# The residual of a mixture-of-experts layer added by VectorE at the end, in place of two identity passes on TensorE and ScalarE's copy

## Chip, cores, metric

One Trainium2 chip, all 8 cores, one launch. Each core computes 256 of the 2048 tokens and there is no exchange between cores. The metric is the device time of the slowest core in microseconds (us).

## What is computed

```
x = layernorm(x + linear_attention(x))            # x: 4 x 512 x 128, f32
rw = route(x)                                     # 64 experts, 8 per token, weights
out = x
for e in experts: out += rw[:, e] * down_e(silu(gate_e(x)) * up_e(x))   # inner width 88
out += shared_mlp(x)                              # inner width 176
return layernorm(out)
```

The `x` in the last sum, the attention part's normalised output, is the residual that this case is about.

## The kernel before

Each core first does the attention of its 256 tokens (two tiles of 128) and normalises. The result is transposed: `x1ts` holds it as 128 features by 256 tokens in f32, in SBUF. ScalarE rounds it to `x1th` (f32r, a form that TensorE takes in one pass) and VectorE writes the rest of it, `x1tl`. `x1th + x1tl` is `x1ts`.

The experts' weights stand in 23 units of two chunks of 128 hidden rows. For each unit TensorE computes gate and up (`gate_up(u)`), ScalarE the SiLU, VectorE the product (`product(u)`) and, but for unit 0, the product with the routing weights `rt` (`weigh(u)`), and TensorE the down projection. A gate or up chunk of units 2 and later is three passes of 256 columns (`split_product`, L797 to L799: upper weights by `x1th`, lower weights `wl` by `x1th`, upper weights by `x1tl`). GpSimd computes `wl` from the weights `wh` that ScalarE rounded. The down projection of units 0 to 10 takes the weights as f32 (`native_down`, L849, each matmul two passes in hardware), that of units 11 to 20 is split in three (`down`, L797 to L799 again). All of these add into one PSUM region, `outb`: 128 features by 256 tokens in bank 2. The last two units, 21 and 22, are computed the other way round, tokens by features (`whole_down`, L857), into `tail[0]` and `tail[1]` in banks 6 and 7.

Each engine's order is written out by hand, and semaphores join them. Three places matter here.

Before the first `native_down`, TensorE transposes the routing weights (L881) and then puts the residual into `outb` by two identity passes, L885 and L886, the first with `start=True`, which overwrites the region. The identity in f32r, `identr`, is written by ScalarE during the attention (L383, semaphore `s_idr`).

At the end, when the last `down` has counted `s_d`, ScalarE copies `outb` to `osb` in two halves (L454). TensorE, which has gone on with `whole_down(22, 0)`, waits for `s_osb` and transposes the half into `tail[0]` by a matmul with the identity (L917, `osb` is the stationary operand, so its weight load waits); the same for the other tile. VectorE then takes statistics of each `tail` (L478), aggregates, normalises (L490), and two transfers write the result.

Of the kernel before, what the change touches and what calls it, by code (L numbers as in the profile page):

```python
# [20 lines left out]
P = 128  # L21
OWN = BATCH * SEQ // CORES
TILES = OWN // P
# [15 lines left out]
UNITS = (SC + RC) // CPU  # L39
# [17 lines left out]
WHOLE = (UNITS - 2, UNITS - 1)  # L57
# [31 lines left out]
def build(nc, a_in, b_in, x_pre_in, const_in, pre_in, router_in, w_units, out):  # L89
    f32 = mybir.dt.float32  # L90
    f32r = mybir.dt.float32r
    ALU = mybir.AluOpType
    ACT = mybir.ActivationFunctionType
# [3 lines left out]
    with ctx:  # L97
        def sb(name, shape, dt=f32):
            return ctx.enter_context(nc.sbuf_tensor(name, shape, dt))

        def sem(name):
            return ctx.enter_context(nc.semaphore(name))
# [15 lines left out]
        ident = in_const[:, C_IDENT:C_IDENT + P]  # L118
# [36 lines left out]
        x1ts = sb("x1ts", [P, OWN])  # L155
        x1th = sb("x1th", [P, OWN], f32r)
        x1tl = sb("x1tl", [P, OWN], f32r)
        identr = sb("identr", [P, P], f32r)


        sfc = sb("sfc", [P, TILES * GROUPS, GE])
# [24 lines left out]
        osb = sb("osb", [P, OWN])  # L186
# [23 lines left out]
        def scratch(lo, width):  # L210
# [8 lines left out]
        outb = bank[2][:, 0:OWN]  # L219
# [17 lines left out]
        s_numt, s_ao, s_y = sem("s_numt"), sem("s_ao"), sem("s_y")  # L237
        s_bn, s_mv, s_std, s_rstd, s_x1 = sem("s_bn"), sem("s_mv"), sem("s_std"), sem("s_rstd"), sem("s_x1")
        s_warm = sem("s_warm")
        s_x1t, s_x1ts, s_x1h, s_x1l, s_idr = (sem("s_x1t"), sem("s_x1ts"), sem("s_x1h"), sem("s_x1l"),  # L240
                                              sem("s_idr"))
        s_lg, s_sig, s_route, s_rw = sem("s_lg"), sem("s_sig"), sem("s_route"), sem("s_rw")
        s_sc, s_sfc, s_best = sem("s_sc"), sem("s_sfc"), sem("s_best")
        s_gtake = sem("s_gtake")
# [3 lines left out]
        s_hhi, s_hlo, s_hlo_pool, s_d = sem("s_hhi"), sem("s_hlo"), sem("s_hlo_pool"), sem("s_d")  # L248
        s_osb, s_ot, s_yo, s_out = sem("s_osb"), sem("s_ot"), sem("s_yo"), sem("s_out")

        def hidden(u):

            if u in LATE:
                return hid[LATE.index(u)]
            return hid[u % HID] if u < NATIVE else ubk[u % U_BANKS][:, :]
# [68 lines left out]
        def _(act):  # L324
            S = nc.scalar
# [49 lines left out]
            def scores_copy(t):  # L375

                for g in (2, 3):
                    act.wait_ge(s_score, QUADS * t + g + 1)
                    S.activation(att[:, t, g, :], score[t][g][:, :], ACT.Copy).then_inc(s_att_act, 1)  # L379

            scores_copy(0)
            scores_copy(1)
            S.activation(identr[:, :], ident, ACT.Copy).then_inc(s_idr, 1)  # L383

            def reciprocals(t):
                act.wait_ge(s_rdt, t + 1)
# [62 lines left out]
                    split(u + 4)  # L449
            table(3, ACT.Sqrt)  # L450

            act.wait_ge(s_d, UNITS - len(WHOLE))
            for t in range(TILES):
                S.activation(osb[:, P * t:P * t + P], outb[:, P * t:P * t + P], ACT.Copy).then_inc(s_osb, 1)  # L454
            for t in range(TILES):
                deviation(1, t)
            for t in range(1, TILES):
# [4 lines left out]
        def _(dve):  # L462
            V = nc.vector
# [110 lines left out]
            def weigh(u):  # L574
                dve.wait_ge(s_p, u + 1)
                h = hidden(u).rearrange("p (c t) -> p c t", c=CPU)
                V.tensor_tensor(h, h, (rtb if u < NATIVE else rt[:, :]).unsqueeze(1).to_broadcast([P, CPU, OWN]), ALU.mult).then_inc(s_h, 1)  # L577
# [77 lines left out]
            product(UNITS - 1)  # L655
            weigh(UNITS - 1)


            for t in range(TILES):
                dve.wait_ge(s_ot, t + 1)  # L660
# [7 lines left out]
        def _(pe):  # L668
            mm = nc.tensor.matmul
# [75 lines left out]
            for g in range(QUADS):  # L745
                last = mm(dent[QW * g:QW * g + QW, :], same_head_of, prod[:, DW * g:DW * g + DW], start=True, stop=True,
                          skip_group_check=True)
# [94 lines left out]
            def native_down(u):  # L842

                if u < SC // CPU:
                    pe.wait_ge(s_p, u + 1)
                else:
                    pe.wait_ge(s_h, u + 1 - SC // CPU)
                for c in range(CPU):
                    last = mm(outb, raw[:, u % RAW_SLOTS, P * (2 * CPU + c):P * (2 * CPU + c) + P],  # L849
                              hidden(u)[:, OWN * c:OWN * c + OWN], start=False, stop=True, skip_group_check=True)  # L850
                last.then_inc(s_d, 1)

            def whole_down(u, t):
# [27 lines left out]
                last = transpose(rtb[:, P * t:P * t + P], rwd[:, t].rearrange("p e r -> p (e r)"), ident)  # L881
            last.then_inc(s_rtt, 1)

            pe.wait_ge(s_idr, 1)
            mm(outb, identr[:, :], x1th[:, :], start=True, stop=False, skip_group_check=True)  # L885
            mm(outb, identr[:, :], x1tl[:, :], start=False, stop=False, skip_group_check=True)  # L886
            native_down(0)
            gate_up(8)
            native_down(1)
            gate_up(9)  # L890
            native_down(2)
            native_down(3)
            gate_up(10)
# [95 lines left out]
```

## Time and profile before

| | |
|---|---|
| median of 3 runs | 79.72 us (79.60 to 79.75) |
| the profiled execution, slowest core | 79.73 us |
| its span on that core (core 6) | 78.1 us; the other cores 77.4 to 77.9 |
| granted TensorE clock, core 6 | 1.000 of full speed |
| TensorE busy | 71.6 us, 92% of the span |
| VectorE, ScalarE, GpSimd busy | 50.2, 46.8 and 38.7 us |
| TensorE's share of the chain that ended last | 89% |

The span is the time from the core's first to its last instruction. The chain that ended last is found by going back from the last instruction, at each step to what released it. In rows of a timeline the first number is the start in us from the span's start, the second the time in us, `x2` means that two instructions of a kind are merged, and brackets hold the idle time ahead and who ended it. PE is TensorE's matmul, PEld its weight load, DVE VectorE, ACT ScalarE, POOL GpSimd.

### The profile page before, as it was taken

Reading aid. Unit: us, or ns where it says so; the run is one execution under the profiler, and the core shown is the slowest. Engines: PE = TensorE matmul, PEld = TensorE weight load, DVE = VectorE, ACT = ScalarE, POOL = GpSimd, SP = SyncE. Lnnn points to the kernel's source line nnn. Section 1 sums busy time; section 2 is a strip of 40 time slices with the busy share of each in tenths; the row PEclk is TensorE's granted clock in tenths of the full one; section 3 lists DMA queues with packets and bytes.
Section 4 is the critical chain, followed back from the end, with each engine's and each line's share of the span. In section 5 each row is a group of like instructions: output and inputs, shape, how many; then the busy total and the mean of one; then the engine's idle time right before and its main releaser. Section 6 shows DMA issues by size and latency. Waiting matters only on the chain.

```text
span 78.1 us, 1896 instructions; the slowest of 8 cores (77.4 to 78.1 us)
## 1 busy us (share of the span) xinstructions
PE 71.6 (92%) x570; PEld 63.2 (81%) x570; DVE 50.2 (64%) x131; ACT 46.8 (60%) x92; POOL 38.7 (50%) x33
## 2 busy tenths in 40 slices
PE   2999999989899999999999999999999999999900
PEld 1358394765789999999999999999999999999700
DVE  0007376635536889979998054398988888596270
ACT  0737683586649887976306426777887755694230
POOL 5100014605702999999903673877789542424000
PEclk9999999999999999999999999999999999999999
DMA  0755999999999400006568898930000000000002
GB/s 0 211 158 100 331 303 230 308 309 288 272 316 328 170 0 0 0 0 171 142 152 263 198 264 231 263 142 0 8 0 0 0 8 0 0 0 8 0 0 67
DMA packets 4474, 10.24 MB, mean 131 GB/s; under 512 B 496, under 2 KB 1520, under 8 KB 4464
## 3 DMA queue, kind: packets, MB, share of 16 engines
q1 hardware_dynamic: 4320, 10.05, 44.9%
q8 instruction: 5, 0.08, 0.4%
q10 hardware_dynamic: 144, 0.07, 0.3%
q14 instruction: 5, 0.04, 0.1%
HBM read 9.98 MB, written 0.13 MB: 129 GB/s over the span
## 4 chain that ended last, share of the span: by engine, by line
PE 89%; DVE 3%; issue 3%; ACT 0%; DVEq 0%
PE psum L798 16%; PE psum L797 16%; PE psum L799 16%; PE psum L849 12%; PE psum L829 5%; PE psum L675 5%; PE psum L703 3%; PE psum L740 3%; PE psum L857 2%; PE psum L684 2%; PE psum L690 1%; PE psum L682 1%; PE psum L772 1%; PE psum L686 1%; DVE bns L478 1%
## 5 line engine op out<-in xcount | busy, mean ns | idle before, releaser
L307 POOL TENSOR_TENSOR wl<-raw,wh 128x512 fp32r<-128x512 f32 (+1 forms) x21 | 32.3, 1559 | 16.1 <-ACT wh L332 15.9
L797 PE MATMUL psum<-x1th,wh 128*128 128x256 f32 x84 | 25.1, 299 | 0.0
L798 PE MATMUL psum<-x1th,wl 128*128 128x256 f32 x84 | 23.7, 282 | 0.0
L799 PE MATMUL psum<-x1tl,wh 128*128 128x256 f32 x84 | 23.5, 280 | 0.0
L797 PEld LDWEIGHTS psum<-x1th,wh 128*128 128x128 f32 x84 | 15.9, 189 | 0.2
L798 PEld LDWEIGHTS psum<-x1th,wl 128*128 128x128 f32 x84 | 15.8, 188 | 0.2
L799 PEld LDWEIGHTS psum<-x1tl,wh 128*128 128x128 f32 x84 | 15.9, 189 | 0.0
L332 ACT ACTIVATE wh<-raw 128x512 fp32r<-128x512 f32 (+1 forms) x21 | 15.1, 729 | 0.0
L415 ACT ACTIVATE qx<-psum 128x512 f32<-128x512 f32 x12 | 7.2, 599 | 6.9 <-PE psum L799 6.5
L415 ACT ACTIVATE gates<-psum 128x512 f32<-128x512 f32 x11 | 6.6, 598 | 7.3 <-PE psum L799 4.4
L849 PE MATMUL psum<-att,raw 128*128 128x256 f32 x44 | 10.8, 378 | 0.0
L849 PEld LDWEIGHTS psum<-att,raw 128*128 128x128 f32 x44 | 7.8, 189 | 0.7
L301 POOL TENSOR_SCALAR_AFFINE_SELECT att<-att 128x512 f32<-128x512 f32 x4 | 2.4, 635 | 10.5 <-ACT att L379 10.5
L577 DVE TENSOR_TENSOR att<-att,psum 128x512 f32<-128x512 f32 x10 | 6.5, 678 | 0.6 <-ACT rt L425 0.6
L337 ACT ACT_TABLE_LOAD x4 | 5.1, 1283 | 2.3 <-POOL ones L295 2.2
L572 DVE TENSOR_TENSOR att<-psum,qx 128x512 f32<-128x512 f32 x8 | 5.5, 689 | 1.1 <-ACT qx L415 1.1
L675 PE MATMUL psum<-idle 128*128 128x512 bf16 x12 | 4.5, 503 | 1.5 <-DVE idle L515 1.5
L797 PE MATMUL psum<-hhi,wh 128*128 128x256 f32 x20 | 5.7, 286 | 0.0
L798 PE MATMUL psum<-hhi,wl 128*128 128x256 f32 x20 | 5.6, 282 | 0.0
L799 PE MATMUL psum<-hlo,wh 128*128 128x256 f32 x20 | 5.6, 282 | 0.0
L577 DVE TENSOR_TENSOR psum<-psum,rt 128x512 f32<-128x512 f32 x8 | 5.5, 689 | 0.0
L581 DVE TENSOR_TENSOR hlo<-psum,hhi 128x512 fp32r<-128x512 f32 x8 | 5.4, 681 | 0.0
(127 smaller groups left out, 109.6 us busy)
## 6 DMA issues: line engine op xcount, KB each, us to landing
raw<-w_units SPq DMA_DIRECT2D x23, 384.0 KB, 6.8
in_pre<-pre_in SPq DMA_DIRECT2D x1, 208.5 KB, 3.9
in_a<-a_in SPq DMA_DIRECT2D x1, 192.0 KB, 2.5
in_b<-b_in SPq DMA_DIRECT2D x1, 130.5 KB, 3.5
in_xpre<-x_pre_in SPq DMA_DIRECT2D x1, 128.0 KB, 3.4
in_const<-const_in SPq DMA_DIRECT2D x1, 128.0 KB, 3.6
in_router<-router_in SPq DMA_DIRECT2D x1, 128.0 KB, 4.2
out<-yo SPq DMA_DIRECT2D x1, 64.0 KB, 1.6
```

Source lines behind the costliest of these rows:

```text
L307: G.tensor_tensor(wl[:, u % W_SLOTS, 0:width(u)], raw[:, u % RAW_SLOTS, 0:width(u)], wh[:, u % W_SLOTS, 0:width(u)].bitcast(f32), ALU.subt ...
L332: S.activation(wh[:, u % W_SLOTS, 0:width(u)], raw[:, u % RAW_SLOTS, 0:width(u)], ACT.Copy)\
L337: S.activation(warm[:, n:n + 1], ones[:, 0:1], func).then_inc(s_warm, 1)
L415: S.activation(sil[u % SIL_SLOTS], gbk[u % G_BANKS][:, :], ACT.Silu).then_inc(s_silu, 1)
L572: V.tensor_tensor(hidden(u), ubk[u % U_BANKS][:, :], sil[u % SIL_SLOTS], ALU.mult).then_inc(s_p, 1)
L577: V.tensor_tensor(h, h, (rtb if u < NATIVE else rt[:, :]).unsqueeze(1).to_broadcast([P, CPU, OWN]), ALU.mult).then_inc(s_h, 1)
L581: V.tensor_tensor(hlo[:, u % H_SLOTS, :], hidden(u), hhi[:, u % H_SLOTS, :].bitcast(f32), ALU.subtract).then_inc(s_hlo, 1)
L675: mm(dst[:, :].rearrange("p (k c) -> p k c", k=4), idle[:, :], idle[:, :].unsqueeze(1).to_broadcast([P, 4, P]), start=True, stop=True, ski ...
L797: mm(dst, big, hi, start=start, stop=False, skip_group_check=True)
L798: mm(dst, small, hi, start=False, stop=False, skip_group_check=True)
L799: return mm(dst, big, lo, start=False, stop=stop, skip_group_check=True)
L849: last = mm(outb, raw[:, u % RAW_SLOTS, P * (2 * CPU + c):P * (2 * CPU + c) + P], hidden(u)[:, OWN * c:OWN * c + OWN], start=False, stop=T ...
```

## The change

`identr`, its copy on ScalarE, the semaphore `s_idr` and the two identity passes go. The first matmul of `native_down(0)` overwrites `outb` instead of adding to it. ScalarE's two copies of `outb` go, and VectorE writes `osb` as the sum of `outb` and `x1ts`, in two halves.

```diff
-            S.activation(identr[:, :], ident, ACT.Copy).then_inc(s_idr, 1)
...
-            act.wait_ge(s_d, UNITS - len(WHOLE))
-            for t in range(TILES):
-                S.activation(osb[:, P * t:P * t + P], outb[:, P * t:P * t + P], ACT.Copy).then_inc(s_osb, 1)
...
+            dve.wait_ge(s_d, UNITS - len(WHOLE))
+            for t in range(TILES):
+                own = slice(P * t, P * t + P)
+                V.tensor_tensor(osb[:, own], outb[:, own], x1ts[:, own], ALU.add).then_inc(s_osb, 1)
...
-                              hidden(u)[:, OWN * c:OWN * c + OWN], start=False, stop=True, skip_group_check=True)
+                              hidden(u)[:, OWN * c:OWN * c + OWN], start=(u == 0 and c == 0), stop=True,
+                              skip_group_check=True)
...
-            pe.wait_ge(s_idr, 1)
-            mm(outb, identr[:, :], x1th[:, :], start=True, stop=False, skip_group_check=True)
-            mm(outb, identr[:, :], x1tl[:, :], start=False, stop=False, skip_group_check=True)
```

TensorE's order from the last split pass of unit 7, before (line numbers are those of each kernel, so they differ by a few lines after the change):

```order
L797 MATMUL psum<-x1th,wh 128x256
L798 MATMUL psum<-x1th,wl 128x256
L799 MATMUL psum<-x1tl,wh 128x256
L881 MATMUL psum<-in_const,rwd 128x128 x2
L885 MATMUL psum<-x1th,identr 128x256
L886 MATMUL psum<-x1tl,identr 128x256
L849 MATMUL psum<-att,raw 128x256 x2
```

and after the change, where the transposes are followed by the first native down:

```order
L795 MATMUL psum<-x1th,wh 128x256
L796 MATMUL psum<-x1th,wl 128x256
L797 MATMUL psum<-x1tl,wh 128x256
L880 MATMUL psum<-in_const,rwd 128x128 x2
L847 MATMUL psum<-att,raw 128x256 x2
```

VectorE's order at the end, from `weigh(21)`, before:

```order
L577 TENSOR_TENSOR att<-att,rt 128x512
L572 TENSOR_TENSOR att<-psum,gates 128x512
L577 TENSOR_TENSOR att<-att,rt 128x512
L478 BN_STATS bns<-psum 128x6
L482 BN_AGGR mv<-bns 128x2
```

and after, with the two adds between `weigh(22)` and the statistics; the rest stands as it did:

```order
L571 TENSOR_TENSOR att<-att,rt 128x512
L566 TENSOR_TENSOR att<-psum,gates 128x512
L571 TENSOR_TENSOR att<-att,rt 128x512
L655 TENSOR_TENSOR osb<-psum,x1ts 128x128 x2
L472 BN_STATS bns<-psum 128x6
L476 BN_AGGR mv<-bns 128x2
```

## Rows read from the trace of the kernel before

**Rows 1.** The waits of TensorE: who waited for whom; total us, times, longest.

```profile
PE psum L675 <- DVE idle L515: 1.5, 1, 1.5
PE psum L772 <- DVE aot L474: 0.4, 1, 0.4
PE psum L829 <- DVE x1ts L496: 0.3, 1, 0.3
```

**Rows 2.** The chain that ended last, around the identity passes: start, us, what.

```profile
33.26 0.22 PE psum L881 x2
33.47 0.13 PE psum L885
33.60 0.12 PE psum L886
33.72 0.86 PE psum L849 x4
```

**Rows 3.** Timeline of VectorE, GpSimd and TensorE behind the identity passes.

```profile
34.12 1.28 DVE L577 TENSOR_TENSOR att<-att,psum 128x512 f32<-128x512 f32 x2 [0.56 <-ACT rt L425]
...
32.54 6.69 POOL L307 TENSOR_TENSOR wl<-raw,wh 128x512 fp32r<-128x512 f32 x4
...
35.84 1.03 PE L849 MATMUL psum<-att,raw 128*128 128x256 f32 x4
```

**Rows 4.** Timeline of the last microseconds.

```profile
69.74 1.42 POOL L312 TENSOR_TENSOR hlo<-att,hhi 128x512 fp32r<-128x512 f32 x1 [2.53 <-ACT hhi L421]
...
70.72 0.99 DVE L577 TENSOR_TENSOR att<-att,rt 128x512 f32<-128x512 f32 x1
...
72.24 0.28 PE L799 MATMUL psum<-hlo,wh 128*128 128x256 f32 x1
...
72.62 0.45 ACT L454 ACTIVATE osb<-psum 128x128 f32<-128x128 f32 x2 [1.50 <-PE psum L799]
73.01 0.30 PEld L917 LDWEIGHTS psum<-in_const,osb 128*128 128x128 f32 x2 [0.24 <-issue]
73.04 0.46 PE L917 MATMUL psum<-in_const,osb 128*128 128x128 f32 x2
...
73.61 0.30 DVE L478 BATCH_NORM_STATS2 bns<-psum 128x6 f32<-128x128 f32 x1 [1.89 <-PE psum L917]
73.67 0.30 PEld L917 LDWEIGHTS psum<-in_const,osb 128*128 128x128 f32 x2
```

**Rows 5.** Instructions by line: ns min/median/max, first and last start us.

```profile
L454 ACT ACTIVATE osb<-psum x2: 271/274/277, 72.6 to 72.8; 128x128 f32<-128x128 f32 x2
...
L474 DVE TENSOR_TENSOR aot<-psum,rdt x2: 290/291/292, 15.7 to 18.2; 128x128 f32<-128x128 f32 x2
...
L496 DVE COPY x1ts<-psum x2: 274/282/291, 19.5 to 21.8; 128x128 f32<-128x128 f32 x2
...
L490 DVE TENSOR_SCALAR yo<-psum,mv,rstd x2: 408/408/409, 75.0 to 75.6; 128x128 f32<-128x128 f32 x2
...
L577 DVE TENSOR_TENSOR att<-att,psum x10: 673/677/689, 34.1 to 45.3; 128x512 f32<-128x512 f32 x10
...
L577 DVE TENSOR_TENSOR att<-att,rt x4: 681/682/992, 63.9 to 70.7; 128x512 f32<-128x512 f32 x4
```

**Rows 6.** Timeline: VectorE's result and the weight load that takes it, twice.

```profile
15.74 0.29 DVE L474 TENSOR_TENSOR aot<-psum,rdt 128x128 f32<-128x128 f32 x1 [0.63 <-ACT rdt L387]
...
16.26 0.30 PEld L772 LDWEIGHTS psum<-in_router,aot 128*128 128x128 f32 x2 [0.53 <-issue]
...
21.84 0.29 DVE L496 COPY x1ts<-psum 128x128 f32<-128x128 f32 x1 [0.56 <-PE psum L785]
...
22.24 0.41 PEld L829 LDWEIGHTS psum<-x1ts,raw 128*128 128x128 f32 x3 [0.26 <-issue]
```

**Rows 7.** Timeline of ScalarE at the copy of the identity.

```profile
14.14 0.31 ACT L383 ACTIVATE identr<-in_const 128x128 fp32r<-128x128 f32 x1
15.36 0.45 ACT L387 ACTIVATE rdt<-psum 128x128 f32<-128x128 f32 x2 [0.91 <-PE psum L755]
```

More of the change, by code:

```diff
@@ L157, in build @@
         x1tl = sb("x1tl", [P, OWN], f32r)
-        identr = sb("identr", [P, P], f32r)
         sfc = sb("sfc", [P, TILES * GROUPS, GE])
@@ L239, in build @@
         s_warm = sem("s_warm")
-        s_x1t, s_x1ts, s_x1h, s_x1l, s_idr = (sem("s_x1t"), sem("s_x1ts"), sem("s_x1h"), sem("s_x1l"),
-                                              sem("s_idr"))
+        s_x1t, s_x1ts, s_x1h, s_x1l = (sem("s_x1t"), sem("s_x1ts"), sem("s_x1h"), sem("s_x1l"))
         s_lg, s_sig, s_route, s_rw = sem("s_lg"), sem("s_sig"), sem("s_route"), sem("s_rw")
```

## Prediction

> **What bounds the kernel now.** I read four views: TensorE's list of waits, the chain of waits around the two identity passes, the timeline of the last microseconds, and the durations by line of what stands there.
>
> TensorE's list of waits holds three entries [rows 1]: the first matmul of all, one on `aot` and one on `x1ts`. All three belong to the attention part and to the start of the first units, so from the first split unit on TensorE is never recorded as waiting for another engine until the end. The chain shows the same at the place of the change [rows 2]: two transposes, the identity passes L885 and L886 and the first native down (L849) follow each other end to end, 33.26, 33.47, 33.60, 33.72, without a gap. Here TensorE is the bound, and what leaves its queue leaves the path.
>
> The end is different [rows 4]. The last pass of the last `down` starts at 72.24 and ends at 72.24 + 0.28 = 72.52. ScalarE begins to copy the output bank at 72.62, 0.10 later. Its first copy takes 0.27 and ends at about 72.90, the weight load that takes it as its stationary operand starts at 73.01 and the matmul L917 at 73.04. The weight loads sat idle for 0.24 before that (the four loads of `whole_down`, L857, are done by then). So the first copy is on the path: pass, 0.10, copy, 0.11, load. The second is not: its load starts only at 73.67, behind the `whole_down` of the other tile.
>
> **The change part by part.**
>
> *Two identity passes removed.* In the chain they are pieces of 0.13 and 0.12, 0.25 together [rows 2]. The pass ahead is a transpose of 128 columns, and the first pass of 256 columns behind it seems to carry the odd 0.01 (L886, like every later pass of this kind, is 0.12); behind the change that first pass is L849. I take 2 × 0.12 = 0.24, with 0.25 as the other end.
>
> *Does that gain last to the end?* All behind it must be ready 0.24 earlier. What TensorE itself sets going (SiLUs, products, upper and lower halves) moves with it. What does not is what was started before 33.3. The first such supply is `weigh(1)`: VectorE starts the pair `weigh(1)`, `weigh(2)` at 34.12, as soon as ScalarE has written `rt` from the transposes, which do not move [rows 3]. The first ends at 34.12 + 0.68 = 34.80, with the 0.68 of [rows 5]. Native down 1, which needs it, starts at 35.84, after the change at 35.60: 0.80 to spare. GpSimd starts the lower weights of units 10 to 13 at 32.54 [rows 3], so those of units 8 and 9, next on TensorE, were done before. Price nothing; if the cover were gone, at most the 0.24 comes back.
>
> *The wait on `identr` and ScalarE's copy for it.* The copy stands at 14.14, and the next work of ScalarE, `rdt` at 15.36, waited 0.91 for TensorE [rows 7]. It fills idle time; price nothing.
>
> *`start=True` moves to the first native down.* Same number of passes. It overwrites where the identity pass did before; price nothing.
>
> *The copies move to VectorE and become adds.* VectorE's last work ahead is `weigh(22)`, which ends at 70.72 + 0.99 = 71.71 [rows 4], 0.9 ahead of the time at which the bank is ready, so the new wait finds VectorE free. Three pieces then replace three:
> - TensorE's end to the engine's start: 0.10 for ScalarE; for VectorE, L917's first pair ends at 73.04 + 0.46 = 73.50 and the statistics start at 73.61, 0.11 [rows 4]. Difference +0.01, which is rounding as much as cost.
> - The operation: ScalarE's copies took 271 to 277 ns. The nearest add is the product L474, 128 × 128, one operand from PSUM and one from SBUF, f32 out to SBUF, as here: 290 to 292 ns [rows 5]. Difference +0.017. The bounds are VectorE's plain copy of a 128 × 128 from PSUM (L496, 274, difference 0) and its dearest pass over one (L490, 408 to 409, difference +0.13). I take L474 since shape, engine and operands are the same.
> - The end of the operation to the weight load: 72.90 to 73.01 is 0.11 for ScalarE. For VectorE there are two kinds of rows [rows 6]. `x1ts` ends at 21.84 + 0.29 = 22.13 and the load of L829 starts at 22.24: 0.11, where TensorE waits for one semaphore. `aot` ends at 15.74 + 0.29 = 16.03 and the load of L772 starts at 16.26: 0.23, where it waits for two (`s_ao`, then `s_in_router`). L917 waits for `s_osb` alone, so I take 0.11; 0.23 is the other end, difference +0.12.
>
> Sum of the tail: +0.01 + 0.017 + 0 ≈ +0.02, between 0 and +0.13 for one bound missed (+0.25 for both).
> The second add, in the time of before: the first ends at 72.63 + 0.29 = 72.92, the second at the latest 0.30 later, at 73.22, and with 0.11 its load could start at 73.33. It is due at 73.67, or 0.02 later with the first load; all of it moves 0.24 ahead together. 0.34 to spare, hidden. VectorE's statistics, queued behind both adds, begin only at 73.61, after both.
>
> The Trainium skill (ScalarE: Activation LUTs, What ACT_TABLE_LOAD costs) prices a 128-element ACTIVATE with immediates at 186 + 0.833 × 128, an estimate of 293 ns, and (VectorE: DVE Perf Modes, The TRN2 errata) an f32 two-operand add at (128 + 151) / 0.96, an estimate of 291 ns. By the pages the exchange is free; by this trace ScalarE's copy is 17 ns cheaper than they would have it against VectorE, so the sum goes by the rows.
>
> *Total.* −0.24 + 0.02 = −0.22. The profiled execution took 79.73 (span 78.1, the rest around it untouched), the runs' median is 79.72. 79.73 − 0.22 = **79.51**, 0.28% faster. A change of 0.2%, 0.16 us, is about what a measurement of this kernel tells from none.
>
> **The rivals.**
>
> *R1, the handoff eats half of it.* VectorE's add runs at L490's 0.41, or its signal needs 0.23 as that of `aot` did. For it: both numbers are in the trace for VectorE and 128 × 128. Against: L490 has two per-partition scalars, `aot` has two waits. Time: either puts 0.12 onto the forecast, 79.51 + 0.12 = 79.63. Within 0.2% of before. Chance 0.18.
>
> *R2, the freed 0.24 turns into a wait further on.* Either a supply that seemed early is late, or a transfer of weights is. The time is then that of before plus the tail, 79.73 + 0.02 = 79.75. Against it: the list of waits [rows 1] and the 0.80 at `weigh(1)`. Chance 0.08.
>
> *R3, slower: the add is held by GpSimd.* `weigh(22)`, a product with both inputs in SBUF, took 992 ns where its like took 681, and GpSimd's subtraction ran from 69.74 to 71.16 over it [rows 4, 5]. The new add is the first VectorE work on the last handoff that could be held so; ScalarE's copy was not. GpSimd's last operation ends at 71.16, 1.47 ahead of the add's start at 72.63. If it ended x behind that start, the add would be late by x, and the kernel is slower by over 0.16 once x is above 0.38, that is once GpSimd runs 1.85 later than today; at worst by a whole operation of 1.42, 79.51 + 1.42 = 80.93. Further against it: products that read one operand from PSUM ran at 673 to 689 ns [rows 5], part of them under GpSimd's run from 32.54 to 39.23 [rows 3]. The rule that speaks against this change is the Trainium skill's (SBUF — State Buffer, Who interferes with whom): a VectorE operation with two SBUF inputs and a GpSimd operation that reads SBUF lock each other out. By that rule the new add, with one input in PSUM, is not of the kind, and the trace agrees as far as those rows go. Chance 0.08, most of it for what no row shows.
>
> **How the numbers follow.** Forecast (0.24 off TensorE, 0.02 on the tail): 0.66, its own range 79.44 to 79.57. R1 0.18, R2 0.08, R3 0.08. The range reaches down to 79.73 − 0.25 + 0 = 79.48 less 0.12 for the spread of the three runs (79.60 to 79.75, −0.12 from the median), 79.36; up to R1's 79.63 and 0.05 more of that spread, 79.68. That leaves out R2 and R3, 0.16, and a little of R1. Faster by over 0.2% is the forecast, 0.66; within it R1 and R2, 0.26; slower R3, 0.08.
>
> **What would show each step.** The transposes directly followed by L849's like, its pieces 0.24 or 0.25 earlier. Still only three waits of TensorE. The first add about 0.11 behind the last pass, 0.29 long, and the load 0.11 behind it; the idle time of the weight loads ahead of it 0.26 instead of 0.24. An add of 0.4, a gap of 0.23, or a fourth wait on TensorE would make the prediction wrong, as would an unchanged span with all these steps in place.

## The result and the profile after

The changed kernel takes 79.42 us (median of 10 runs, 79.25 to 79.53) against 79.62 for the kernel before, run beside it. The ratio is 0.9974 (95% interval 0.9962 to 0.9986): 0.26% or 0.20 us faster, where 0.22 was forecast. A second comparison gave 0.9964 (0.9948 to 0.9981), see the last experiment. Both intervals exclude no change. Neither shows that the gain is over 0.2%, as they reach down to 0.14% and 0.19%; only the two central values lie above it.

The profiled execution took 79.52 us, its slowest core is core 7 with a span of 77.9 (core 6 with 78.1 before). The waits of TensorE, the answer to [rows 1] (columns: total us, times, longest):

```profile
PE psum L673 <- DVE idle L509: 1.5, 1, 1.5
PE psum L701 <- DVE fk L521: 1.1, 1, 1.1
PE psum L770 <- DVE aot L468: 0.4, 1, 0.4
PE psum L827 <- DVE x1ts L490: 0.3, 1, 0.3
PE psum L680 <- DMA in_a<-a_in: 0.2, 1, 0.2
```

Two of the five are new, on `fk` (L701) and on the input `in_a` (L680). Both belong to the first 9 us, ahead of everything that the change touches; other cores of the kernel before have the one on `fk` too (0.7 on core 1, 0.4 on core 7). Behind unit 2 there is still none.

The chain around the place where the passes stood, against [rows 2] (start, us, what):

```profile
33.34 0.22 PE psum L880 x2
33.56 0.87 PE psum L847 x4
```

The transposes are followed directly by the first native down. The two pieces of 0.13 and 0.12 are gone, and L847 (L849 before) has 0.87 instead of 0.86. That may be the odd 0.01 behind a transpose, moved to it; it is as small as the rounding.

VectorE and TensorE behind it, against [rows 3]:

```profile
34.21 1.29 DVE L571 TENSOR_TENSOR att<-att,psum 128x512 f32<-128x512 f32 x2 [0.56 <-ACT rt L422]
```

and TensorE's native down 1:

```profile
35.68 1.02 PE L847 MATMUL psum<-att,raw 128*128 128x256 f32 x4
```

`weigh(1)` ends at 34.21 + 0.68 = 34.89 and native down 1 starts at 35.68, 0.79 later.

The end, against [rows 4]:

```profile
72.08 0.28 PE L797 MATMUL psum<-hlo,wh 128*128 128x256 f32 x1
72.09 0.53 PEld L856 LDWEIGHTS psum<-raw,att 128*128 128x128 f32 x4
...
72.47 0.49 DVE L655 TENSOR_TENSOR osb<-psum,x1ts 128x128 f32<-128x128 f32 x2 [0.91 <-PE psum L797]
72.88 0.30 PEld L913 LDWEIGHTS psum<-in_const,osb 128*128 128x128 f32 x2 [0.26 <-issue]
...
73.47 0.30 DVE L472 BATCH_NORM_STATS2 bns<-psum 128x6 f32<-128x128 f32 x1 [0.51 <-PE psum L913]
73.54 0.30 PEld L913 LDWEIGHTS psum<-in_const,osb 128*128 128x128 f32 x2
...
75.50 0.41 DVE L484 TENSOR_SCALAR yo<-psum,mv,rstd 128x128 f32<-128x128 f32 x1
```

The last pass ends at 72.08 + 0.28 = 72.36, the first add starts at 72.47, and the load that takes it at 72.88, after an idle time of 0.26 (0.24 before). The two adds by line (ns min, median, max), against L454's in [rows 5]:

```profile
L655 DVE TENSOR_TENSOR osb<-psum,x1ts x2: 282/287/292, 72.5 to 72.7; 128x128 f32<-128x128 f32 x2
```

The first add of 0.29 ends at 72.76, and the load starts 0.12 later. So pass to add 0.11, add 0.29, add to load 0.12: 0.52 together. From ScalarE's pass to its load it was 73.01 − 72.52 = 0.49, in pieces 0.10, 0.27 and 0.11, where the rounding hides 0.01.

### The profile page after: what moved, and what is told of

Read it like the earlier page. It is cut to its first block, busy times and chain, and to the rows that moved or that the text cites. A ratio compares the mean times of both kernels' runs of the same rounds, so it can differ in the third digit from the quotient of the medians.

```text
span 77.9 us, 1890 instructions; the slowest of 8 cores (77.3 to 77.9 us)
## 1 busy us (share of the span) xinstructions
PE 70.2 (90%) x568; PEld 62.3 (80%) x568; DVE 50.8 (65%) x133; ACT 46.0 (59%) x89; POOL 38.7 (50%) x33
## 4 chain that ended last, share of the span: by engine, by line
PE 82%; DVE 5%; DMA 4%; issue 3%; ACT 1%; DVEq 0%; ACTq 0%
PE psum L796 16%; PE psum L795 16%; PE psum L797 16%; PE psum L847 12%; PE psum L827 5%; DMA in_a<-a_in 4%; PE psum L701 3%; PE psum L738 3%; PE psum L856 2%; PE psum L680 1%; PE psum L770 1%; DVE qx L519 1%; DVE bns L472 1%; DVE yo L484 1%; PE psum L730 1%
## 5 line engine op out<-in xcount | busy, mean ns | idle before, releaser
L847 PE MATMUL psum<-att,raw 128*128 128x256 f32 x44 | 10.8, 379 | 0.0
L847 PEld LDWEIGHTS psum<-att,raw 128*128 128x128 f32 x44 | 7.8, 189 | 0.7
```

## Where the time goes, by stage

Three starts on the slowest core of each profile split the span: the transposes of the routing weights (L881 before), the weight loads of `whole_down(22, 0)` (the PEld row of L857 at 72.24 before, of L856 at 72.09 after), and the second normalise (the last `yo` row, 75.63 before, 75.50 after). Here they are for every kernel of this study, the differences worked out from the starts.

| kernel | to the transposes | from there to the last loads | from there to the second normalise |
|---|---|---|---|
| before | 33.09 | 39.15 | 3.39 |
| changed | 33.17 | 38.92 | 3.41 |
| changed, again (e10) | 32.87 | 38.90 | 3.42 |
| e1 passes out, ScalarE's copy | 33.32 | 38.91 | 3.40 |
| e2 passes in, VectorE's add | 33.09 | 39.13 | 3.42 |
| e3 eight passes more | 33.11 | 40.10 | 3.39 |
| e4 second wait | 33.29 | 38.92 | 3.52 |
| e5 GpSimd beside the add | 33.20 | 38.91 | 3.42 |
| e6 GpSimd beside an SBUF add | 33.23 | 38.92 | 3.98 |
| e7 SBUF add alone | 33.29 | 38.90 | 3.62 |
| e8 all last products first | 33.17 | 38.90 | 3.43 |
| e9 half of them first | 33.26 | 38.90 | 3.32 |

The second and third columns repeat to 0.02 where the code in them is the same. The first does not: it ranges over 0.45 for code that is almost the same.

The same three starts can be read on the other cores. The middle stage is 39.13 to 39.15 on all eight cores of the kernel before and 38.90 to 38.92 on all eight of the changed one, and the last is 3.39 to 3.40 against 3.41 to 3.42. From the transposes to the second normalise that makes 42.52 to 42.54 before and 42.32 to 42.34 after, a gain of 0.21 on the mean, ten times what the cores differ by. The first stage is 32.86 on five cores of the kernel before, and 32.86 to 32.88 on five of the changed one; the slowest core, which the metric takes, is in both the one with the latest transposes.

Three more rows give the starts of the kernel before that are in none of the groups, the transposes, the last weight loads and the second normalise:

```profile
33.09 0.38 PE L881 MATMUL psum<-in_const,rwd 128*128 128x128 f32 x2
...
72.24 0.53 PEld L857 LDWEIGHTS psum<-raw,att 128*128 128x128 f32 x4
...
75.63 0.41 DVE L490 TENSOR_SCALAR yo<-psum,mv,rstd 128x128 f32<-128x128 f32 x1
```

## The experiments

**e1, the passes alone.** The kernel before, with these lines out and `start=(u == 0 and c == 0)` in `native_down`; the residual is in no sum.

```diff
-            S.activation(identr[:, :], ident, ACT.Copy).then_inc(s_idr, 1)
...
-            pe.wait_ge(s_idr, 1)
-            mm(outb, identr[:, :], x1th[:, :], start=True, stop=False, skip_group_check=True)
-            mm(outb, identr[:, :], x1tl[:, :], start=False, stop=False, skip_group_check=True)
```

> The kernel before without the two identity passes and without the copy for `identr`; ScalarE still copies the bank at the end. The residual of the second layer is left out of the sum. If the gain is the two passes on a TensorE that never waits, this takes off 0.24 us (ratio 0.9970), a little more than the whole change did (0.9974), because the tail is ScalarE's of before. If the gain came from the tail (VectorE's add in place of ScalarE's copy), this shows nothing (1.0000). If the freed time is lost in a later wait (R2), TensorE's list of waits has a new entry behind unit 7.

Measured: ratio 0.9979 (0.9963 to 0.9996), 79.59 against 79.79. The chain (start, us, what):

```profile
33.49 0.22 PE psum L880 x2
33.70 0.87 PE psum L848 x4
```

```profile
72.23 0.28 PE L798 MATMUL psum<-hlo,wh 128*128 128x256 f32 x1
72.23 0.53 PEld L856 LDWEIGHTS psum<-raw,att 128*128 128x128 f32 x4
...
75.63 0.41 DVE L489 TENSOR_SCALAR yo<-psum,mv,rstd 128x128 f32<-128x128 f32 x1
```

The middle stage is 72.23 − 33.32 = 38.91, 0.24 below before; the tail is 3.40, ScalarE's of before. The passes are the gain, and R2's new wait is not there. The forecast of 0.9970 lies within the interval of the measured ratio. On the profiled core the transposes start late, at 33.32 against 33.09, which hides nearly all of the gain in its span of 78.0; here TensorE waited 1.3 us for the input `in_xpre`. The row of TensorE's waits in e1:

```profile
PE psum L689 <- DMA in_xpre<-x_pre_in: 1.3, 1, 1.3
```

**e2, the exchange alone.** The kernel before with ScalarE's two copies out and VectorE's two adds in; the passes stay, so the residual is added twice.

```diff
-            act.wait_ge(s_d, UNITS - len(WHOLE))
-            for t in range(TILES):
-                S.activation(osb[:, P * t:P * t + P], outb[:, P * t:P * t + P], ACT.Copy).then_inc(s_osb, 1)
...
+            dve.wait_ge(s_d, UNITS - len(WHOLE))
+            for t in range(TILES):
+                own = slice(P * t, P * t + P)
+                V.tensor_tensor(osb[:, own], outb[:, own], x1ts[:, own], ALU.add).then_inc(s_osb, 1)
```

> The kernel before with its two identity passes, but with VectorE's add in place of ScalarE's two copies. The residual is added twice. The exchange alone: +0.02 to +0.03 us by the forecast (from the start of the last down pass to the start of the first matmul with `osb` 0.82 to 0.83 instead of 0.80, ratio 1.0003), +0.12 by R1 (ratio 1.0015). A ratio below 0.999 would say that the tail carried part of the gain.

Measured: ratio 1.0006 (0.9991 to 1.0022). Its end in the timeline:

```profile
72.22 0.53 PEld L858 LDWEIGHTS psum<-raw,att 128*128 128x128 f32 x4
...
72.61 0.49 DVE L658 TENSOR_TENSOR osb<-psum,x1ts 128x128 f32<-128x128 f32 x2 [0.91 <-PE psum L800]
73.01 0.30 PEld L918 LDWEIGHTS psum<-in_const,osb 128*128 128x128 f32 x2 [0.26 <-issue]
...
75.64 0.41 DVE L487 TENSOR_SCALAR yo<-psum,mv,rstd 128x128 f32<-128x128 f32 x1
```

From the last loads to the second normalise 75.64 − 72.22 = 3.42 against 3.39: +0.03. The forecast of +0.02 to +0.03 holds, R1's +0.12 does not. The time alone, with an interval 0.31% wide, could not have told them from each other; the stage can, and it is 3.41 to 3.43 on all eight cores. Its parts add up to the whole: −0.24 (e1) and +0.03 (e2) give −0.21, and the changed kernel has 38.92 + 3.41 against 39.15 + 3.39, −0.21.

**e3, eight passes more.** The kernel before with the pair of passes four more times, so the residual is added five times:

```diff
             mm(outb, identr[:, :], x1tl[:, :], start=False, stop=False, skip_group_check=True)
+            for _ in range(4):
+                mm(outb, identr[:, :], x1th[:, :], start=False, stop=False, skip_group_check=True)
+                mm(outb, identr[:, :], x1tl[:, :], start=False, stop=False, skip_group_check=True)
```

> The kernel before with four more pairs of identity passes behind the first pair, eight passes more. The residual is added five times. If each pass costs its 0.119 us on the path, the time grows by 0.95 us (ratio 1.0119) and all later work of TensorE stands that much later. If part of it were hidden in some later slack, it grows by less.

Measured: ratio 1.0117 (1.0098 to 1.0136), +0.93 us of 79.79. The chain, the first added pass, the last, and L849 behind it:

```profile
33.73 0.12 PE psum L888
...
34.57 0.12 PE psum L889
34.69 0.86 PE psum L849 x4
```

Each added pass is a piece of 0.12, and the middle stage grows from 39.15 to 40.10, 0.95 / 8 = 0.119 for each. No slack swallows any of it: the price of a pass holds from −2 to +8 of them.

**e4, a second wait.** The changed kernel with one line more ahead of each L913:

```diff
                 pe.wait_ge(s_osb, t + 1)
+                pe.wait_ge(s_in_router, 16)
```

> The changed kernel with one more wait of TensorE in front of each matmul with `osb`: on `s_in_router`, which has long been counted. R1 took its 0.23 us handoff from `aot`, where TensorE waits for two semaphores. If the second wait is what makes 0.23 out of 0.11, the gap from the end of the first add to the weight load grows from 0.12 to about 0.23 us here, the first matmul with `osb` comes 0.11 later, and with it the end. If 0.23 had another cause (the matmul's place behind an idle time), the gap stays 0.12.

Measured: ratio 0.9988 (0.9971 to 1.0005).

```profile
72.21 0.53 PEld L856 LDWEIGHTS psum<-raw,att 128*128 128x128 f32 x4
...
72.59 0.49 DVE L655 TENSOR_TENSOR osb<-psum,x1ts 128x128 f32<-128x128 f32 x2 [0.92 <-PE psum L797]
73.10 0.30 PEld L914 LDWEIGHTS psum<-in_const,osb 128*128 128x128 f32 x2 [0.37 <-issue]
```

The add takes 0.29 as before and ends at 72.88; the load starts at 73.10, 0.22 later instead of 0.12. The tail is 3.52, +0.11 on the changed kernel's. So a second wait, long fulfilled, turns 0.12 into 0.22 at this place. `aot` with its 0.23 in [rows 6] has the same two waits in the same order, and `s_in_router` is the second of them there too; that the 0.23 is their price, and not that of VectorE's signal, is argued from this, as the wait at `aot` itself was not varied. It was one of the two numbers on which R1 stood; the other, L490's 0.41 for the operation, falls with the add's measured 0.29.

**e5 to e7, is the add held by GpSimd?** The changed kernel with these lines, where e5 has the first hunk, e7 the second, and e6 both. The lines that set up `ospc`, `ospd` and the two spare semaphores are left out here. None of the results is used.

```diff
+            pool.wait_ge(s_h, UNITS - 1)
+            for k in range(2):
+                G.tensor_tensor(ospc[:, k, :], vx[:, 0:4, :].rearrange("p a b -> p (a b)"),
+                                vx[:, 4:8, :].rearrange("p a b -> p (a b)"), ALU.subtract).then_inc(s_spare, 1)
...
             dve.wait_ge(s_d, UNITS - len(WHOLE))
+            V.tensor_tensor(ospd[:, :], x1ts[:, 0:P], causal, ALU.add).then_inc(s_spare2, 1)
             for t in range(TILES):
```

> The changed kernel with two more subtractions of 128x512 on GpSimd, both inputs in SBUF, started when `weigh(22)` is done, so that GpSimd runs from about 71.7 to 74.4 us, over both adds. Their result is not used. R3 (the add is held like `weigh(22)`, 0.99 instead of 0.68 us): the first add ends only when the first subtraction does, about 0.3 to 0.5 us late, and the time grows by as much. The Trainium skill (SBUF — State Buffer, Who interferes with whom) names only VectorE operations with two SBUF inputs; by it and by the products from PSUM at 0.68 us beside GpSimd's run: the add stays at 0.29 us and starts 0.11 us behind the pass, no change.

> As the run before it with GpSimd's two subtractions, and with one more VectorE add ahead of the two, 128x128 with both inputs in SBUF, its result not used. If two SBUF inputs are what GpSimd holds, this one waits until the first subtraction ends (about 73.1 us): it shows 0.6 to 0.9 us instead of about 0.2, and the two adds and the end come that much later than in the run without GpSimd. If nothing is held, the time equals that of the run without GpSimd.

> The changed kernel with the one more VectorE add with both inputs in SBUF ahead of the two, 128x128, its result not used, and no subtraction on GpSimd. It costs its own time on the path, about 0.2 us: both sides expect the same here, it is the measure for the run before.

Measured: e5 0.9979 (0.9963 to 0.9996), e6 1.0056 (1.0034 to 1.0077), e7 1.0005 (0.9985 to 1.0025). e5, GpSimd over both adds:

```profile
71.74 2.50 POOL L326 TENSOR_TENSOR ospc<-vx 128x512 f32<-128x512 f32 x2 [0.69 <-DVE att L578]
...
72.50 0.49 DVE L662 TENSOR_TENSOR osb<-psum,x1ts 128x128 f32<-128x128 f32 x2 [0.91 <-PE psum L804]
72.91 0.30 PEld L920 LDWEIGHTS psum<-in_const,osb 128*128 128x128 f32 x2 [0.26 <-issue]
```

e6, with the add from SBUF ahead of them:

```profile
71.76 2.55 POOL L326 TENSOR_TENSOR ospc<-vx 128x512 f32<-128x512 f32 x2 [0.69 <-DVE att L578]
...
72.53 0.65 DVE L660 TENSOR_TENSOR ospd<-x1ts,in_const 128x128 f32<-128x128 f32 x1 [0.91 <-PE psum L805]
73.11 0.47 DVE L663 TENSOR_TENSOR osb<-psum,x1ts 128x128 f32<-128x128 f32 x2
73.51 0.30 PEld L921 LDWEIGHTS psum<-in_const,osb 128*128 128x128 f32 x2 [0.83 <-issue]
```

e7, the same add without GpSimd:

```profile
72.58 0.29 DVE L656 TENSOR_TENSOR ospd<-x1ts,in_const 128x128 f32<-128x128 f32 x1 [0.91 <-PE psum L801]
...
73.19 0.30 PEld L917 LDWEIGHTS psum<-in_const,osb 128*128 128x128 f32 x2 [0.47 <-issue]
```

In e5 GpSimd runs from 71.74 to 74.24, over both adds; they start 0.11 behind the pass (72.11 + 0.28 = 72.39), take 0.49 together as in the changed kernel, and the tail is 3.42. The add with one operand in PSUM is not held. In e7 the added add puts the tail to 3.62, 0.21 above the changed kernel's. In e6 the same add, with both operands in SBUF, takes 0.65 instead of 0.29 and ends at 73.18, just behind the end of the first subtraction (71.76 + half of 2.55 = 73.04), and the tail is 3.98 against 3.62, +0.36. The two adds behind it, 0.47 together, run at full speed while GpSimd works on. So the hold exists, and of the two forms tried it strikes the one with two SBUF inputs. The Trainium skill (SBUF — State Buffer, Who interferes with whom) states that a VectorE instruction with two SBUF inputs contends with a GpSimd instruction that reads SBUF, and that one with at most one SBUF input does not, outside the two-port modes, of which it says that `tensor_tensor`, the form of the add, has none. The trace agrees in both, with 0.65 in e6 and 0.49 for the two adds in e5. R3 falls for this change. `weigh(22)` with its 0.99 has two SBUF inputs beside GpSimd and fits the rule; that instruction itself was not varied. The size fits too: when it started at 70.72, GpSimd had 71.16 − 70.72 = 0.44 left, and it took 0.31 longer than its like; in e6 0.51 was left, and the add took 0.36 longer. In both that is 0.13 to 0.15 less than what was left of GpSimd's operation, an estimate, as GpSimd's ends are rough.

**e8, all of the last products first.** Where TensorE waits 0.26 for the add, it could work. The changed kernel with the loop split:

```diff
             for t in range(TILES):
                 whole_down(WHOLE[1], t)
+            for t in range(TILES):
                 pe.wait_ge(s_osb, t + 1)
```

> The changed kernel, but at the end TensorE does `whole_down` of unit 22 for both tiles before it waits for `osb`, so the wait for the add is covered by four more passes. The first matmul with `osb` starts about 0.07 us later, the second about 0.43 earlier. The second tile's statistics then start right behind the first tile's aggregate instead of waiting for TensorE. By the timeline that is worth about 0.1 us at the end: 0.3 below the kernel before (ratio 0.9962). A rival: the end is bound by VectorE's and ScalarE's chain of small operations behind the first tile, which starts later, and then it costs 0.07 (ratio 0.9983).

Measured: ratio 0.9983 (0.9969 to 0.9997); the tail is 3.43, not better than the changed kernel's 3.41.

```profile
72.96 0.53 PEld L914 LDWEIGHTS psum<-in_const,osb 128*128 128x128 f32 x4
...
74.24 0.29 ACT L339 ACTIVATE std<-mv,in_b 128x1 f32<-128x1 f32 x1 [3.31 <-DVE mv L476]
74.47 0.18 DVE L476 BATCH_NORM_AGGREGATE mv<-bns 128x2 f32<-128x6 f32 x1
74.64 0.17 DVE L480 RECIPROCAL rstd<-std 128x1 f32<-128x1 f32 x1
...
74.91 0.41 DVE L484 TENSOR_SCALAR yo<-psum,mv,rstd 128x128 f32<-128x128 f32 x1
...
75.50 0.41 DVE L484 TENSOR_SCALAR yo<-psum,mv,rstd 128x128 f32<-128x128 f32 x1
```

The forecast of −0.1 failed and its rival of a small loss came nearer. The times are best counted from the last loads, 72.07 here and 72.09 in the changed kernel. The second tile's statistics did come earlier (their aggregate starts at 2.40 instead of 2.46), but the first tile came later (its load at 0.89 instead of 0.79), and the end hangs on the first tile's chain: its deviation ends at 74.24 + 0.29 = 74.53, the reciprocal starts at 74.64, 2.57 instead of 2.55 behind the loads, and the first normalise at 74.91, 2.84 instead of 2.83.

**e9, half of them.** Only what fits into the 0.26: one of the two chunks for the second tile goes ahead of the first matmul with `osb`. `whole_chunk(u, t, c)`, whose definition is left out here, is one chunk of `whole_down(u, t)`, two passes.

```diff
-            for t in range(TILES):
-                whole_down(WHOLE[1], t)
+            whole_down(WHOLE[1], 0)
+            whole_chunk(WHOLE[1], 1, 0)
+            for t in range(TILES):
+                if t:
+                    whole_chunk(WHOLE[1], 1, 1)
                 pe.wait_ge(s_osb, t + 1)
```

> The changed kernel, but one of the two chunks (two passes, 0.22 us) of `whole_down` of unit 22 for the second tile is done before TensorE waits for the first half of `osb`, the other after the first matmul with it. The 0.26 us in which TensorE waits for the add take up the 0.22, so the first tile is not later (against 0.07 to 0.09 when all four passes were moved) and the second matmul with `osb` starts about 0.22 earlier. VectorE's aggregate of the second tile then no longer stands in front of the first tile's reciprocal, which moves 0.09 ahead, and the end with it: 0.1 us below the changed kernel, ratio to the kernel before about 0.9962. A rival: the end moves by nothing, as in the run with all four passes moved.

> The changed kernel again, on the same chip as the run beside it: 0.22 us below the kernel before by the sum of the forecast, 0.20 by its first measurement (0.9974).

Measured side by side: e9 0.9945 (0.9924 to 0.9967), median 79.35; the changed kernel again, e10, 0.9964 (0.9948 to 0.9981), median 79.40; before 79.67.

```profile
72.16 0.53 PEld L856 LDWEIGHTS psum<-raw,att 128*128 128x128 f32 x4
...
72.61 0.30 PEld L912 LDWEIGHTS psum<-raw,att 128*128 128x128 f32 x2
...
72.95 0.30 PEld L922 LDWEIGHTS psum<-in_const,osb 128*128 128x128 f32 x2
...
74.62 0.16 DVE L480 RECIPROCAL rstd<-std 128x1 f32<-128x1 f32 x1
...
75.48 0.41 DVE L484 TENSOR_SCALAR yo<-psum,mv,rstd 128x128 f32<-128x128 f32 x1
```

No weight load waits any more: L912's two follow at 72.61, and L922 starts at 72.95, 0.79 behind the last loads as in the changed kernel (72.88 − 72.09). The tail is 75.48 − 72.16 = 3.32, 0.09 less than 3.41, where 0.1 was forecast, and it is 3.32 on all eight cores. In time e9 is faster than the kernel before; the 0.05 between its median and that of the changed kernel lies within overlapping intervals, so that part is shown by the stage and not by the time.

## Why the prediction was right

It forecast 79.51 in a range from 79.36 to 79.68 from a base of 79.73. The measured 79.42 lies in that range, but 0.02 below the narrower one of the likeliest case, 79.44 to 79.57, because the kernel before took 79.62 beside it. The ratio put on the forecast's base gives 79.73 × 0.9974 = 79.52. That this is within 0.01 of 79.51 is luck in part, as the interval alone spans 0.19 us; the sum is borne out by the stages, −0.21 on the mean of the cores. The likeliest case was the one that came.

- *Two passes at 0.12 each on the path.* The middle stage lost 0.23 in the changed kernel, 0.24 in e1 alone, and gained 0.119 per pass in e3. Whether the odd 0.01 stayed, at L847, is not shown at this size.
- *The gain lasts to the end.* No wait of TensorE behind unit 2, `weigh(1)` 0.79 ahead of its use where 0.80 was forecast. R2 falls.
- *ScalarE's copy for `identr` is free.* With it gone the transposes start at 32.86 to 32.88 on five cores of the changed kernel, and with it at 32.86 on five of the kernel before, so it cost nothing there. No run removed it alone.
- *The tail, +0.02.* It was +0.02 by the changed kernel's slowest core, where its other cores have 3.42, and +0.03 by e2's. The prediction's own terms, 0.01 + 0.017, add up to 0.027, which it put down as 0.02; unrounded, its total is −0.21. The three pieces: pass to add 0.11 (taken 0.11), the add 0.282 to 0.292 (taken 0.291), add to load 0.12 (taken 0.11). The last is the piece that was a hundredth small. L474 was the right row; L490's 0.41 was not. The lower bound, L496's 274, is the shorter of that line's two; their median is 282. Beside it the prediction compares ScalarE's copy with two estimates and gets 17 ns where its own numbers make it 19; nothing hangs on that.
- *One wait, 0.11, not two, 0.23.* At the place of the change shown by e4.
- *The second add is hidden.* The second L913's load starts at 73.54, behind L856's loads without idle time.
- *R3's hold.* It exists (e6 against e7) and does not reach this form of add (e5).
- *Still only three waits of TensorE.* This sign failed as it was worded: a fourth wait was to make the prediction wrong, and the profile after has five. The two more stand ahead of 9 us, and they differ from core to core in the kernel before as well; behind the place of the change, where the sign was meant to look, there is none. It should have been limited to that stretch.

What the prediction had no term for is the scatter of the first stage, 0.45 between slowest cores. It gave the spread of three runs for it, of which the upper side is 0.03 (79.72 to 79.75) and not the 0.05 that it added; that was enough here.

## What to carry to other kernels

Where an engine has no waits, an instruction removed from its queue is worth its pitch, the time from its start to that of the next (0.119 here), not its duration in the timeline (0.28). Work moved to another engine at a handoff is priced in three pieces, signal in, operation, signal out, and each from a row of the same shape and the same number of waits. An idle time at a handoff can take up other work only as long as that work fits into it: two passes in 0.26 gained 0.09, four gained nothing.

## What the runs showed of the hardware that was not expected

- A second wait on a semaphore counted long ago delays the weight load behind it by 0.10 us (0.22 against 0.12, e4), and the tail by 0.11.
- A VectorE add of 128x128 with both operands in SBUF took 0.65 instead of 0.29 us beside a GpSimd subtraction from SBUF, the same with one operand in PSUM 0.28 to 0.29 beside it.
- The slowest core is mostly chosen within the first 12 us. The second start of the matmul on `fk` (L703 before, L701 after) stands at 11.62 on five cores of each kernel, at 11.86 on core 6 of the kernel before and at 11.93 on core 7 of the changed one, and the transposes are late by the same, 33.09 and 33.17 against 32.86. In e1 the two slowest cores waited 1.3 and 1.4 us for `in_xpre`; core 6 of the kernel before was late without such a wait, so the cause is open in part. From the transposes to the second normalise the eight cores of each of the two kernels agree to 0.02.
